# Stage openings of a six-stage transformer kernel made inside the stage ahead, layer norm behind the MLP product, and a reduce in place of an add

**Trace summary.** How to read it: one execution, slowest core, us unless ns; L and a number is a source line. 1 busy time by engine, 2 the same in 40 slices (tenths; PEclk the granted TensorE clock), 3 DMA queues, 4 the chain that set the end, 5 groups by cost and what they waited for, 6 DMA issues and landing times. The chain is left out here.

```text
span 3521.8 us, 118898 instructions
## 1 busy us (share of the span) xinstructions
PE 3447.1 (98%) x39075; PEld 3163.7 (90%) x39075; DVE 2825.7 (80%) x6878; ACT 2800.2 (80%) x11157; POOL 2088.2 (59%) x2250
## 2 busy tenths in 40 slices
PE   8999999999999999999989999999999999999989
PEld 8999999999999999989888898989888888888879
DVE  6777777786666666677789999999899999999943
ACT  7888888888888888875567888888788888888878
POOL 4444444444444444445577777777777777777744
PEclk9999999999999999999999999999999999999999
DMA  6000000000000000000000000000000000000001
GB/s 146 0 0 0 0 0 0 0 18 2 0 0 0 0 0 0 0 25 0 0 2 0 0 0 0 0 0 0 17 2 0 0 0 0 0 0 0 1 12 37
DMA packets 33111, 23.16 MB, mean 7 GB/s; under 512 B 13103, under 2 KB 29551, under 8 KB 33007
## 3 DMA queue, kind: packets, MB, share of 16 engines
q1 hardware_dynamic: 32719, 20.76, 2.4%
q10 hardware_dynamic: 288, 1.05, 0.1%
HBM read 17.61 MB, written 4.19 MB: 6 GB/s over the span
## 5 line engine op out<-in xcount | busy, mean ns | idle before, releaser
L639 ACT ACTIVATE probs<-bank,neg_max 128x128 f32<-128x128 f32 (+1 forms) x4096 | 1442.0, 381 | 118.2 <-DVE neg_max L914 110.8
L436 POOL TENSOR_TENSOR probs<-probs,inv_sum 128x1024 f32<-128x1024 f32 (+1 forms) x512 | 944.0, 1844 | 774.0 <-DVE inv_sum L921 774.0
L639 ACT ACTIVATION_READ_ACCUMULATOR probs<-bank,neg_max 128x1 f32 x4096 | 915.1, 223 | 0.0
L914 DVE TENSOR_REDUCE neg_max<-bank 128x4 f32<-128x512 f32 (+1 forms) x1024 | 654.1, 659 | 31.0 <-PE bank L1230 17.1
L955 DVE TENSOR_TENSOR rot_mul<-bank,turns 128x512 f32<-128x512 f32 (+1 forms) x1024 | 644.6, 670 | 4.2 <-PE bank L1187 3.1
L1240 PE MATMUL bank<-ident,probs 128*128 128x128 f32 (+1 forms) x4096 | 587.5, 276 | 8.8 <-POOL probs L436 6.5
L648 ACT ACTIVATE probsT<-bank 120x512 f32<-120x512 f32 (+1 forms) x640 | 373.3, 611 | 277.6 <-PE bank L1240 277.5
L462 POOL TENSOR_TENSOR qT<-rot_mul 128x512 f32<-128x512 f32 x256 | 329.7, 1288 | 406.2 <-DVE rot_mul L955 406.2
L1253 PE MATMUL bank<-probsT,v 128*64 128x128 f32 (+1 forms) x8192 | 505.8, 276 | 4.6 <-ACT probsT L648 4.1
L1263 PEld LDWEIGHTS bank<-w_o,oT 128*128 128x128 f32 x4096 | 487.1, 192 | 20.8 <-DVE oT L936 3.0
L1263 PE MATMUL bank<-w_o,oT 128*128 128x128 f32 x4096 | 499.5, 275 | 1.8 <-DVE oT L936 0.9
(11 more groups left out here) (125 smaller groups left out, 7071.7 us busy)
## 6 DMA issues: line engine op xcount, KB each, us to landing
out<-x_all SPq DMA_DIRECT2D x64, 64.0 KB, 1.5
ctx_all<-in_ctx SPq DMA_DIRECT2D x1, 2880.0 KB, 33.0
w_o<-in_L_xcond_o_w SPq DMA_DIRECT2D x2, 512.0 KB, 12.9
rot_mul<-in_L_xcond_sa_wkv SPq DMA_DIRECT2D x2, 512.0 KB, 4.1
w<-in_L_xcond_ff_w SPq DMA_DIRECT2D x3, 256.0 KB, 4.3
w<-in_L_xcond_ca_wkv SPq DMA_DIRECT2D x2, 384.0 KB, 3.4
rot_mul<-in_L_xcond_q ACTq DMA_DIRECT2D x1, 512.0 KB, 4.5
rot_mul<-in_L_xcond_k ACTq DMA_DIRECT2D x1, 512.0 KB, 5.8
```

The source lines that it names most:

```text
L436: pool.tensor_tensor(pg, pg, r, ALU.mult).then_inc(p_ready, 1)
L639: last = act.activation(probs[:, c_, k, 0:nk], bank[c_][:, k * nk:(k + 1) * nk], ACT.Exp, bias=neg_max[:, par, h:h + 1], accum_out=row_sum ...
L914: dve.tensor_reduce(neg_max[:, par, HC * c_:HC * c_ + HC], bank[c_][:, 0:HC * st["nk"]].rearrange("p (h j) -> p h j", h=HC), AX_X, ALU.max ...
```

**Old kernel.**

| what | value |
|---|---|
| median of 3 runs | 3524.04 us (3522.68 to 3527.44) |
| the profiled execution: its own time, its span | 3523.67 us, 3521.8 us |
| mean granted TensorE clock | 0.996 of full speed |
| TensorE matmul busy | 3447.1 us, 98% |
| TensorE weight load busy | 3163.7 us, 90% |
| VectorE busy | 2825.7 us, 80% |
| ScalarE busy | 2800.2 us, 80% |
| GpSimd busy | 2088.2 us, 59% |

**Computes.**

```python
# block L0: t is cond, one row of 128 for each sequence
h = ada_ln(x, t, n1);  x = attn(h, h) + x              # 16 heads of 64
h = ada_ln(x, t, n2);  x = attn(h, context) + x        # context: 120 x 96 for each sequence
h = ada_ln(x, t, n3);  a, g = split(h @ W1 + b1);  x = (a * gelu(g)) @ W2 + b2 + x
# block L1: the same with rotary q and k, layer-normed context, and an MLP without the gate
x = attn_rot(adaln1(x), adaln1(x)) + x
x = attn_rot(adaln1(x), ln(context)) + x
x = gelu(adaln2(x) @ W1 + b1) @ W2 + b2 + x
# ada_ln / adaln: (x - mean) * rsqrt(var + 1e-5) * scale + shift, scale and shift from cond @ W + b
```

**Change tried.**

- Epsilon: `mean_var_of` has four columns, of which the last two hold 0 and epsilon from the start. `bn_aggr` writes the first two, and a `tensor_reduce` over the pairs (mean, 0) and (variance, epsilon) takes the place of the `tensor_tensor` add of two tiles.
- Gated MLP: VectorE's step runs `gated` first and `layer_norm` behind it.
- Into the MLP stages: layer norms 0 to 3, turns and modulations 0 to 2, low parts 0 and 1 and the first `up` product of the MLP stand in the last steps of the attention stage ahead.
- Out of the gated MLP: layer norms 0 to 3, turns, modulations and low parts of 0 and 1 of the rotary stage stand in the last steps of the MLP. Its last two `down` products stand in the rotary stage behind its first two projections, and their adds and statistics behind the first rotations. The first four projections go to banks 0, 2, 1, 3.
- Start: the bias of the first norm is loaded as two rows below `cond` and transposed with it, the load of `k` waits for that, VectorE in place of ScalarE makes the high part of `k`, and the products for the later tables come behind the first projections.

The core of the diff:

```diff
+        mean_var_of = {k: sb(f"mean_var_{k}", [P, 4]) for k in ("in", "new", "ctx")}
...
+        ROT_FED_BANK = (4, 7, 4, 7)
+        ROT_QK_BANK = (0, 2, 1, 3)
+        MLP_FED_BANK = (1, 3, 1)
...
+        def mlp_after(st, b, at):
+
+            return stages[st["s"] + 1] if isinstance(b, int) and b == at and st["s"] in (1, 4) else None
...
-                load("L0_xcond_n1_b", ld_n1_b)
-                sp.dma_start(cond[:, :], t["cond_1024"]).then_inc(ld_cond, DMA_INC)
+                sp.dma_start(cond[0:NB, :], t["cond_1024"]).then_inc(ld_cond, DMA_INC)
+                sp.dma_start(cond[NB:NB + 2, :], t["L0_xcond_n1_b"].rearrange("(c p) -> c p", c=2)).then_inc(
+                    ld_cond, DMA_INC)
...
+                                for b in range(NB - 2, NB):
+                                    new_inv_std(stages[st["s"] - 1], b)
...
+                def early_lower(after):
+                    for early in range(2):
+                        input_lower(after, early, early)
...
-                for b in range(3):
-                    input_lower(st, b, b)
+                input_lower(st, 2, 2)
                 over(pool, step)
-                for b in range(NB, NB + 2):
-                    step(b, b % SLOTS)
...
-                        for m in "qk":
-                            act.dma_start(raw_w(st, m), st["raw"][m]).then_inc(ld_raw[m], DMA_INC)
-                        for i, m in enumerate("qk"):
-                            part_hi(st, m, i)
+                        act.dma_start(raw_w(st, "q"), st["raw"]["q"]).then_inc(ld_raw["q"], DMA_INC)
+                        act.wait_ge(ld_cond, 2 * DMA_INC)
+                        act.dma_start(raw_w(st, "k"), st["raw"]["k"]).then_inc(ld_raw["k"], DMA_INC)
+                        part_hi(st, "q", 0)
...
+                    after = mlp_after(st, b, NB)
+                    if after and not c_:
+                        for early in range(2):
+                            modulate(after, early, early, MLP_FED_BANK[early])
...
+                    if isinstance(b, int) and b == 0:
+                        modulate(st, 2, 2, MLP_FED_BANK[2])
                     if off(st, b, 3):
                         modulate(*off(st, b, 3), (slot + 3) % SLOTS, TURN_BANK[1 - slot % 2])
+                    if st["gated"] and isinstance(b, int) and b == NB - 2:
+                        for early in range(2):
+                            modulate(stages[st["s"] + 1], early, early, ROT_FED_BANK[early])
...
-                    dve.bn_aggr(mean_var_of[kind][0:src.shape[0], :], stat6[kind][0:src.shape[0], :]).then_inc(
+                    dve.bn_aggr(mean_var_of[kind][0:src.shape[0], 0:2], stat6[kind][0:src.shape[0], :]).then_inc(
...
-                    dve.tensor_tensor(dst, mean_var_of[kind][0:rows, :], zero_eps[0:rows, :], ALU.add).then_inc(
-                        stat_ready[kind], 1)
-
-            dve.memset(zero_eps[:, 0:1], 0.0)
-            dve.memset(zero_eps[:, 1:2], EPS).then_inc(eps_set, 1)
+                    dve.tensor_reduce(dst, mean_var_of[kind][0:src.shape[0], :].rearrange("p (e k) -> p k e", e=2), AX_X,
+                                      ALU.add).then_inc(stat_ready[kind], 1)
...
+                        part_lo(st, "q", 0)
+                        dve.wait_ge(ld_raw["k"], DMA_INC)
+                        dve.tensor_copy(w_part[st["place"]]["k", "hi"][:, :], raw_w(st, "k")).then_inc(hi_done, 1)
+                        part_lo(st, "k", 1)
...
+                                rotate(st, st, e, i, 4 + i if e else ROT_QK_BANK[i])
+                                if not e and i == 1:
+                                    for b in range(NB - 2, NB):
+                                        add_product(stages[st["s"] - 1], b, 5 + b % 2)
...
+                    for at in range(2):
+                        after = mlp_after(st, b, NB - 1 + at)
+                        if after:
+                            for early in range(2):
+                                layer_norm(after, 2 * at + early, early)
...
-                    if off(st, b, 4):
-                        layer_norm(*off(st, b, 4), slot % 2)
                     half = slot % 2
                     if st["gated"] and off(st, b, 0):
                         gated(b - half, slot - half, half)
+                    if off(st, b, 4):
+                        layer_norm(*off(st, b, 4), slot % 2)
+                    if st["gated"] and isinstance(b, int) and b in (NB - 4, NB - 3):
+                        layer_norm(stages[st["s"] + 1], b - (NB - 4), slot % 2)
+                    if st["gated"] and isinstance(b, int) and b == NB - 1:
+                        for early in (2, 3):
+                            layer_norm(stages[st["s"] + 1], early, early % 2)
                     if off(st, b, -2):
                         add_product(*off(st, b, -2), 5 + slot % 2)
                         result_statistics(*off(st, b, -2))
 
-                for b in range(4):
-                    layer_norm(st, b, b % 2)
                 over(dve, step)
-                for b in range(NB, NB + 2):
-                    step(b, b % SLOTS)
+                if not st["gated"]:
+                    for b in range(NB, NB + 2):
+                        step(b, b % SLOTS)
 
             for st in stages:
...
-                    wait(pe, x_done, st["first"])
-                    for b in range(2):
-                        turn(st, b, b, FED_BANK[b])
                     if st["s"] == 0:
-                        other_products()
+                        for b in range(2):
+                            turn(st, b, b, FED_BANK[b])
                     pe.wait_ge(lo_done, 3 * parted.index(st) + (1 if st["s"] == 0 else 3))
                     for e in range(st["lead"]):
                         if e % 2 == 0:
                             pe.wait_ge(parts_ready, st["first"] + e + 2)
                         for i in range(QK):
-                            if e:
-                                pe.wait_ge(qk_copied[i], st["kfirst"] + e)
-                            if st["s"] == 0 and (e, i) == (0, 2):
-                                pe.wait_ge(lo_done, 2)
-                            project_qk(st, e % 2, e - e % 2, i, 4 + i)
-                        if e == 0:
+                            if st["s"] == 0:
+                                if e:
+                                    pe.wait_ge(qk_copied[i], st["kfirst"] + e)
+                                elif i == 2:
+                                    pe.wait_ge(lo_done, 2)
+                                project_qk(st, e % 2, e - e % 2, i, 4 + i)
+                                continue
+                            before = stages[st["s"] - 1]
+                            if e == 0:
+                                if i % 2 == 0:
+                                    pe.wait_ge(hid_ready, before["kfirst"] + NB - 1 + i // 2)
+                                project_qk(st, e, 0, i, ROT_QK_BANK[i])
+                                if i == 1:
+                                    for b in range(NB - 2, NB):
+                                        down(before, b, b % SLOTS)
+                                    for b in range(2, SLOTS):
+                                        pe.wait_ge(h_ready, st["first"] + b - 1)
+                                        turn(st, b, b % 2, ROT_FED_BANK[b])
+                            else:
+                                if e == 1:
+                                    if i in (0, 3):
+                                        pe.wait_ge(h_ready, st["first"] + (SLOTS if i else SLOTS - 1))
+                                    else:
+                                        pe.wait_ge(x_done, st["first"] - 2 + i)
+                                else:
+                                    pe.wait_ge(qk_copied[i], st["kfirst"] + e)
+                                project_qk(st, e % 2, e - e % 2, i, 4 + i)
...
+                    after = mlp_after(st, b, NB)
+                    if after and c_ == 2:
+                        pe.wait_ge(exp_done, (st["kfirst"] + NB) * CH)
+                        for early in range(2):
+                            turn(after, early, early, MLP_FED_BANK[early])
...
+                    after = mlp_after(st, b, NB + OUT_LAG - 1)
+                    if after:
+                        pe.wait_ge(f_lo_done, 1 if after["gated"] else 2)
+                        up(after, 0, 0, 0)
+                        turn(after, 2, 0, MLP_FED_BANK[2])
...
+                    if st["gated"] and isinstance(b, int) and b == NB - 2:
+                        for early in range(2):
+                            pe.wait_ge(h_ready, first + NB - 1 + early)
+                            turn(stages[st["s"] + 1], early, early, ROT_FED_BANK[early])
...
                 pe.wait_ge(ld_w[st["s"]], DMA_INC * len(load_order[st["s"]]))
                 wait(pe, x_done, first)
-                for b in range(3):
-                    if b == 2:
```

(106 more changed lines are left out.)

43 lines of the change are left out of this document (20 added, 23 removed).

**Predicted.** The prediction took TensorE, busy for 98% of the span, to set the end. Its terms, 26 (openings) + 5 (gated MLP) + 8 (rotary) + 1 (start) = 40 us, gave 3484 us, with a range of 3467 to 3502 us.

**After the run.** Run time went down by 1.4%.

The changed kernel takes 3473.57 us in the median (3472.29 to 3478.49, 4 runs) against 3524.99 us, a ratio of 0.9857 (95% interval 0.984 to 0.9874): 51.4 us less, inside the predicted range and 10.4 us below the predicted 3484. The profiled execution took 3473.62 us, its span is 3471.7 us, and its mean granted clock 0.998.

What follows compares the result with a forecast made beforehand.

Steps and rivals of the forecast that it cites:

- TensorE sets the end: Whole kernel: TensorE is busy for 98% of the span, so time comes off only where it idles, waits or clocks lower.
- Openings, 26 us forecast: Three stages whose first inputs now come early: some 26 us back of 42 us lost to idling and clock.
- the idle 30.4 us and the slow clock as one pool: Three stage openings: 30.4 us of TensorE idle time and another 12 us from lower clock, together 42 us.
- The gated MLP, 5 us forecast: Gated MLP: TensorE idles 6.3 us of 140, and the gated product now comes first on VectorE: 5 us.
- The rotary stages, 8 us forecast: Rotary stages: a third of TensorE's 24.4 us idle time, 8 us, should go; weight loads wait 44.6 us for VectorE's rotations.
- GpSimd holds the add: Epsilon add on VectorE: 147 ns at least, 2259 at most, so something outside holds it, most likely GpSimd.
- The reason given for the reduce: Epsilon step on VectorE: a reduce reads one tile in place of two and may not be held.
- Plain attention, 0 us forecast: Plain attention stages: TensorE is never short of work, so nothing comes of the change to the epsilon add there.
- Start, 1 us forecast: Start of the kernel: the change there may give 1 us.
- The way to a slower kernel: Early work waits in TensorE's order at three openings, reduce no faster than add (13 us): about 3533 us; slower, chance 0.02.

**Why the prediction came out near, and where its steps missed.**

**The outcome and its main causes.** The kernel got 51.4 us faster, 40 were forecast. No single part carries it. With the epsilon add put back alone, in the tile that leaves all addresses as they are, the kernel took 16.4 us more; with the layer norm alone put back ahead of the gated product, 13.1 us more; with nothing changed but 32 unused bytes per partition ahead of its tiles, 11.1 us more; and with add, order and old place of the tiles together it was 12.4 us faster than the kernel before, which is what the openings and the start bring. The largest single cause is the reduce in place of the add: 16.4 us, by the medians, though its lead over the other three is within the noise. The four parts sum to 53.0 us, near the 51.4 measured. That the total came so near the forecast is in part luck: one term was far too large and the others were too small.

**TensorE sets the end, and the gains lie where it waits.** TensorE was busy for 98% of the span, and the gains were looked for only where it idles, waits or runs at a lower clock. This holds for the stretches named, but it is incomplete: in plain attention TensorE never idled, and those stages still got faster. The five terms were 26 us for the openings, 5 for the gated MLP, 8 for the rotary stages, 1 for the start and 0 for plain attention.

**Openings, 26 us forecast: missed by more than half.** This is the step that failed. With openings and start alone the kernel gained 12.4 us. By the starts of the matmuls on either side, the way into the gated MLP got 5.1 us shorter and that through the last MLP, its opening included, 5.7, and the opening of the rotary stage gave nothing. The forecast took the idle 30.4 us and the slow clock as one pool of which 60% comes back wherever first inputs come early. At the two MLP openings some of it did. At the rotary opening, the largest part of the pool, it didn't. TensorE's and VectorE's timelines of that opening, before:

```profile
1749.04 1.05 PE L1427 MATMUL bank<-w,kT 128*128 128x128 f32 x8
...
1756.62 0.55 PE L1185 MATMUL bank<-h_hi,w_q_hi 128*128 128x256 f32 x1 [2.03 <-POOL h_lo L449]
...
1758.28 2.57 DVE L955 TENSOR_TENSOR rot_mul<-bank,turns 128x512 f32<-128x512 f32 x4 [3.14 <-PE bank L1187]
...
1771.28 3.80 PE L1230 MATMUL bank<-kT,qT 32*128 32x128 f32 x64 [6.30 <-POOL kT L462]
```

and after:

```profile
1722.03 1.06 PE L1332 MATMUL bank<-w,kT 128*128 128x128 f32 x8
...
1728.27 2.50 DVE L985 TENSOR_TENSOR rot_mul<-bank,turns 128x512 f32<-128x512 f32 x4 [2.92 <-PE bank L1234]
...
1729.24 2.68 PE L1332 MATMUL bank<-w,kT 128*128 128x128 f32 x16
...
1732.88 2.48 DVE L985 TENSOR_TENSOR rot_mul<-bank,turns 128x512 f32<-128x512 f32 x4 [0.63 <-PE bank L1234]
...
1744.06 3.80 PE L1277 MATMUL bank<-kT,qT 32*128 32x128 f32 x64 [7.82 <-POOL kT L472]
```

From the end of the last `up` product of the gated MLP (1749.04 and 1722.03) to the first scores it is 22.2 us before and 22.0 after. The first rotation does start earlier, 6.2 us in rather than 9.2. But the scores wait for sixteen multiplies on VectorE and eight sums on GpSimd, one behind the other, and this chain grew from 13.0 to 15.8 us: the last two `down` products, 16 matmuls in 2.68 us, now stand between the first two projections and the next two, so the second four multiplies start 2.1 us behind the first four, where it was 0.2; and the last adds and statistics of the MLP now fall into the chain, where they stood ahead of it before. The granted clock fell there in both kernels, each time behind idle time of TensorE: it was 0.50, the lower level of 1.2 GHz, from 1755 to 1760 us before, and 0.74 in the mean from 1725 to 1730 us after, where the second half of the first projections starts 0.21 us apart in place of 0.12. That the `down` products and statistics are what lengthened the chain is read from the two traces; no run moved them.

The early inputs themselves came late as well. GpSimd (first fence) and TensorE in the changed kernel:

```profile
1725.44 0.55 POOL L423 TENSOR_TENSOR rstd<-mean_var,minus_half 128x1 f32<-128x1 f32 x1 [2.62 <-DVE mean_var L869]
1725.95 0.86 POOL L459 TENSOR_TENSOR h_lo<-hT,h_hi 128x128 fp32r<-128x128 f32 x2
```

```profile
1726.92 0.36 PE L1232 MATMUL bank<-h_hi,w_q_hi 128*128 128x256 f32 x1 [3.83 <-issue]
```

ScalarE has the high parts of the first two sequences done at 1722.20. Their low parts stand in GpSimd's program behind the inverse root of a late result of the MLP, which waits 2.62 us for VectorE; so they end at 1726.81, and TensorE, idle for 3.8 us, starts the first projection 0.1 us later. The last gated product, whose banks the projections take, ends at 1723.91. An estimate from these times: with the low parts ahead of that inverse root, the first projection could start some 3 us earlier. No run tried it.

**The gated MLP, 5 us forecast: right in kind, too small.** The norm's wait held back the gated product, and that held back TensorE; putting the order back cost 13.1 us. The mis-sized term is the 5 us: it was sized by TensorE's idle time, 6.3 us of 140, but each matmul is drawn 0.28 us long at a pitch of 0.12, so up to 0.16 us of each wait is drawn as busy. The pace tells more: in 110 us of the MLP 973 matmuls start in the changed kernel and 878 with the order put back.

**The rotary stages, 8 us forecast: right in kind, too small.** That GpSimd holds the add was right: all 32 adds between 1900 and 2300 us began under an operation of GpSimd and ended within 0.04 us of the end of one. The reason given for the reduce, that it reads one tile in place of two, was wrong: an add of the two halves of one tile was held as long (1535 ns in the mean against 1544). What counts in these runs is whether an operation has two sources in SBUF or one. The reduce has one and isn't held (157 ns), and the rotary stages shrank by 17.1 us, of which 14.9 us go with the add alone (1600.6 us with it, 1585.7 without). The forecast took a third of the shown idle time of 24.4 us. The 108 adds of the most frequent form gave VectorE back 150 us, but only a tenth of that reached the end: 27 us came back as longer times of the rotary sum, which has two SBUF sources too (921 to 1371 ns in the mean), and VectorE now waits 134 us for scores, which says that TensorE sets the pace.

**Plain attention, 0 us forecast: missed.** The stages gained 4.6 us, not through the add, as was rightly said (with it slow again and no tile moved, they took 1534.8 us, as in the changed kernel), but through the place of the tiles: with 32 unused bytes put ahead of them they took 1541.1 us. The trace of the kernel before shows no wait there from which it could have been forecast.

**Start, 1 us forecast.** It came to 2.6 us, to the first scores. Openings and start together fell 14.6 us short of the 27 forecast, and MLP, rotary and plain stages came out above theirs; that is why the total lies near the forecast.

**The way to a slower kernel.** It was feared that TensorE waits at the openings for early work in its fixed order, and that the reduce is as slow as the add. The first is seen at the rotary opening, where the longer chain cost what the earlier start gave; the second didn't, at 157 ns. The price named for it, about 3533 us, doesn't follow from its own 13 us, which lead from 3524 to 3537 us.

**What to carry to other kernels.**

Look for small operations whose longest run is many times their shortest: a hold behind another engine can be had back by a form of the operation that reads one source in place of two, even when the number of elements doubles. Two halves of one tile are still two sources. Size a loop's wait by instructions per microsecond, not by idle time, where the profile draws instructions longer than their pitch. For the opening of a stage, follow the chain to its first real work, and look on every engine for what stands in its program ahead of the early step; early inputs shorten the chain only up to the first engine that is full or waits in order for something late. And when a change adds or drops a small tile, compare against a run in which only the tile addresses are moved before crediting the change with a few tenths of a per cent.

**What was not expected of the hardware.**

- Moving the SBUF tiles by 32 bytes per partition, with the same instructions, changed the time by 11.1 us of 3473.6 (0.3%) in one kernel and by 5.0 us of 3524.0 (0.14%) in another. The drawn (modelled) duration of the same float32r matmul of 128x256 was 276 ns in the median with `h_hi` at byte 150848, 280 at 150880 and 282 at 150912; the two plain stages took 1534.9, 1539.5 to 1541.2, and 1542.7 us, and from 300 to 1500 us 12644, 12613 and 12591, and 12580 matmuls started. The rule behind it is open; a start on a multiple of 64 bytes isn't enough.
- A VectorE add of 128x2 elements with both sources in SBUF took up to 2259 ns in the kernel before, and all 32 between 1900 and 2300 us ended within 0.04 us of an operation of GpSimd; `rot_mul` of 128x512, with one source in PSUM, took 680 ns in the mean in the kernel before and 681 in the changed one.
